# A two-layer Mamba kernel on one core: lead-in order, row gate, x_proj layout, third-tile B products and a third B slot

## The chip, the cores and the metric

One core of a Trainium2 chip. The time is device microseconds (us) of one execution. Before the change: 2136.84 us, the median of 3 runs (2130.63 to 2139.29).

## The reference

The input is 8 images of 96 channels and 32x32 places, f32. Layer 0 takes each of the 32 rows of an image as a sequence of 32; layer 1 takes the whole image as a sequence of 1024, forwards and backwards, and adds the two. Both are Mamba blocks with 192 inner channels and 16 states; a LayerNorm over channels follows layer 0 and precedes layer 1.

```
xz = u @ W_in                       # 96 -> 2 x 192: x and z
x  = silu(causal_conv4(x) + conv_b)
dt, B, C = split(x @ W_x)           # 192 -> 6 + 16 + 16  (x_proj)
delta = softplus(dt @ W_dt + b_dt)
h[t] = exp(delta[t] * A) * h[t-1] + delta[t] * x[t] * B[t]     # per channel, per state
y[t] = sum over states of h[t] * C[t], plus D * x[t]
out = (y * silu(z)) @ W_out
```

## The kernel before

**Tiling.** Images go in pairs. A pair's 2 x 192 channels are three tiles of 128 partitions: channels 0 to 127 of image 0, of image 1, and the last 64 of both (the third tile, k = 2). Twelve items, rows/forward/backward of four pairs, run in the order R0 R1 F0 B0 R2 F1 B1 R3 F2 B2 F3 B3. An item has 48 steps: 3 tiles x 16 states, each step over 1024 places.

**A step.** ACT makes exp(delta A) (`decay`, L620). The B row is spread over partitions and multiplied by u = delta x in one of two ways. In a *DVE step* PE multiplies a 0/1 selection matrix by the B rows in SBUF into PSUM (`b_ps`, L483; for k = 2 with the ready-made 128-column `sel_m`), and DVE multiplies by u (L784). In a *pool step*, listed in `BY_POOL`, SP loads the row 128 times from memory into one of `B_RING` = 2 slots (L432, L435), and POOL multiplies by u (L855). DVE runs the scan (L817). POOL multiplies the result by the C row that SP has spread into `c_ring` (L861, every step). PE adds the 16 states up in PSUM (`y_ps`, L495) through an identity matrix, 4 steps later; DVE then *takes* the tile out of PSUM and adds it to `yv` (L797). `yv` holds D x, which ACT wrote (L666).

**Jobs.** Everything else of an item is a job with a slot (a step number, `PREP`, `POST` and the like, L127 to L147) in the steps of the item before or after. Each engine's program is written out by `walk` (L360): in each step its phases in a fixed order, the jobs among them. So an engine that waits in a job holds up its later steps. Prep of an item: convolution (L542), silu, x_proj (`dbl`: one job for each half of the places, 96 output rows: B at 0, dt at 32, C at 64), its split into three bf16 parts (`split_hi` DVE L835, `split_mid` ACT L683, `split_lo` DVE L839), `bc_in` on SP (L407: 4 stores of B and C rows to memory, 6 gathers `dt_in`, 3 gathers `b_in`, each for both halves), dt products, softplus, u, and z with its gate silu(z). Post of a rows item: `gated` (POOL, L882: yv times silu(z), 3 per item), output product, LayerNorm. Post of a backward item: `gated`, output product, store.

**SP.** In each step SP issues a B load 6 steps ahead if that is a pool step (it waits until the scan of the pool step two before has freed the slot, L456), then the C load 3 steps ahead (it waits for the product 4 before, L444), then its jobs.

**Lead-in.** SP issues the loads in the order kept weights `wp` (897 KB), taps of layer 0 (288 KB), input weights of both layers (72 KB each), taps of layer 1 (288 KB), `w_dt` (216 KB), x of pair 0 (2 x 384 KB), x of pair 1 (2 x 384 KB). PE, ACT and DVE wait for the weights. After the first split DVE makes constants (L737: `sel`, `sel_m`, split `w_dt`, centred W_out, `w_skip`), and the first dt product follows them.

Of the kernel before, what the change touches and what calls it, by code (L numbers as in the profile page):

```python
# [10 lines left out]
DI = 2 * C  # L11
# [17 lines left out]
X_ROWS = C_AT + 2 * NS  # L29
# [50 lines left out]
SKIP_AT = 10  # L80


def fills_prep(kind, pair, at=None):
# [25 lines left out]
def fills_post(kind, pair, at=None):  # L109

    t = at or POST[kind]
    out = [(t["gated"][k], "gated", k) for k in range(TILES)]
    out += [(t["w_out"][c], "w_out", c) for c in range(4)]
    if kind == ROWS:
# [12 lines left out]
PREP = dict(xr=(0, 2, 4.5, 6.5, 8.5, 10.5), silu=(4, 4, 8.5, 8.5, 12.5, 12.5), skip=(14, 16, 16), dbl=(14.5, 18),  # L127
            dt=(25, 25, 34, 34, 30, 30), u=(26, 35, 31), z=(20, 22, 24, 24, 27, 27))
# [10 lines left out]
SECOND_ROWS = dict(xr=(12, 14, 16.5, 18.5, 20.5, 22.5), silu=(16, 16, 20.5, 20.5, 24.5, 24.5), skip=(26, 28, 30),  # L139
# [3 lines left out]
FIRST_IMAGE = dict(xr=(28, 29, 31, 32, 34, 35), silu=(30, 30, 33, 33, 36, 36), skip=(42, 43, 45),  # L143
# [10 lines left out]
def plan():  # L154
# [13 lines left out]
    now, later = load(0, -2) + load(1, -1) + [(CONSTANTS, "constants", ROWS, 0, 0)], []  # L168
# [45 lines left out]
def build_program(nc, x, wpack, out):  # L214
# [6 lines left out]
    with ExitStack() as ctx:  # L221
# [7 lines left out]
        sel_m = sb("sel_m", [C, NS, 2, P // 2], bf16)  # L229
# [12 lines left out]
        x_out = sb("x_out", [X_ROWS, 2, HALF])  # L242
        parts3 = sb("parts3", [SPLIT_ROWS, 2, 3, HALF], bf16)
# [30 lines left out]
        def y_name(kind, pair):  # L274
# [11 lines left out]
        s_sel, s_w, s_const, s_nega = sem("sel_made"), sem("weights_in"), sem("constants_ready"), sem("a_made")  # L286
        s_taps, taps_in = sem("taps_folded"), sem("taps_in")
# [20 lines left out]
        by_pool = [g % STEPS in BY_POOL[ITEMS[g // STEPS]["kind"]] for g in range(ALL_STEPS)]  # L308
# [38 lines left out]
        BC_LOADS, DT_LOADS = 16 * 3, 16 * len(DT_TERMS)  # L347
# [36 lines left out]

        @block.sync
        def _(sp):
            taps = lambda layer: wpack[0:C, _cols["taps", layer][0]:_cols["taps", layer][0] + TAPS * DI]
            sp.dma_start(wp[:, :], wpack[:, 0:NKEPT]).then_inc(s_w, 16)
            sp.dma_start(w_conv[:, 0, :, :], taps(0).rearrange("p (m c) -> p m c", m=TAPS)).then_inc(s_w, 16)
            for layer in range(2):  # L390
                at = _cols["w_xr", layer][0]
                sp.dma_start(a_ring[0:C, 0, layer * DI:(layer + 1) * DI], wpack[0:C, at:at + DI]).then_inc(s_w, 16)
            sp.dma_start(w_conv[:, 1, :, :], taps(1).rearrange("p (m c) -> p m c", m=TAPS)).then_inc(taps_in, 16)
            sp.dma_start(ring[0:DT_ROWS, 0:2, 0:3 * P],
                         wpack[0:DT_ROWS, _cols["w_dt", 0][0]:].rearrange("p (l c) -> p l c", l=2)).then_inc(s_w, 16)

            def job(name, kind, pair, i, unit):
                if name == "load":
                    dst = source(kind, pair)
                    if pair > 1:  # L400

                        if pair > 2:
                            landed(sp, "z", ROWS, pair - 1, 4, 5)
                        wait(sp, out_stored, 64 * (pair - 2))
                    for b in range(2):
                        sp.dma_start(dst[:, b, :], x[2 * pair + b]).then_inc(x_loaded[pair % 2], 16)
                elif name == "bc_in":  # L407
                    slot = parity(kind, pair)
                    sp.wait_ge(K["c_cut"][kind], 2 * (pair + 1))
                    wait(sp, g_ready, STEPS * (ordinal[kind, pair] - 1))  # L410
                    for h in range(2):
                        sp.dma_start(half(b_rows[slot].rearrange("b n t -> (b n) t"), h),
                                     x_out[0:B_ROWS, h, :]).then_inc(c_kept, 16)
                        sp.dma_start(half(c_rows[slot].rearrange("b n t -> (b n) t"), h),
                                     x_out[C_AT:X_ROWS, h, :]).then_inc(c_kept, 16)

                    landed(sp, "dbl", kind, pair, 0, 1)
                    both = lambda dst: dst.rearrange("p (j t) -> p j t", j=2)
# [45 lines left out]
        def _(pe):  # L464
            pe.wait_ge(s_w, 80)

            def pick(k, n):

                if k < 2:
                    return sel[:, k, n:n + 1].to_broadcast([C, P])  # L470
                return sel_m[:, n, :, :].rearrange("p b c -> p (b c)")

            def look_ahead(g):
# [8 lines left out]
                for j in range(2):  # L482
                    last = nc.tensor.matmul(half(b_ps[:, g % 2, :], j), pick(k, n), half(b_in[:, parity(kind, pair), :], j), start=True, stop=True)  # L483
                last.then_inc(b_ready, 1)

            def sum_half(g, j):
# [4 lines left out]
                kind, pair, k, _ = step_at(g)  # L491
                if kind == FWD and n == SKIP_AT:
# [3 lines left out]
                                 start=(n == 0), stop=(n == NS - 1)).then_inc(g_summed, 1)  # L496
# [53 lines left out]
            def job(name, kind, pair, i, unit):  # L550
                layer = LAYER[kind]
                k, j = i // 2, i % 2
                if name == "xr_first":
                    if i == 0:
                        if kind == ROWS:
                            pe.wait_ge(x_loaded[pair % 2], 32 * (pair // 2 + 1))
                        else:
                            pe.wait_ge(affine_done, 2 * (pair + 1))
                        if kind != BWD and pair == 0:
                            pe.wait_ge(s_taps, layer + 1)  # L560
# [22 lines left out]
                elif name == "dbl":  # L583
                    landed(pe, "silu", kind, pair, i, 2 + i, 4 + i)
                    w = by_batch("w_dbl", layer)
                    product(unit, X_ROWS, [(w[k], half(xs[:, k, :], i)) for k in range(TILES)])
# [3 lines left out]
                elif name == "w_out":  # L590
                    pe.wait_ge(gated_done[kind], 3 * (pair + 1))
# [129 lines left out]

        @block.vector
        def _(dve):
            dve.wait_ge(s_w, 80)
            nc.vector.memset(eps[:, :], EPS)

            def fold(layer):
# [227 lines left out]
```

## Time and profile before

| | us |
|---|---|
| median of 3 runs | 2136.84 |
| the profiled execution | 2136.97 |
| its span, first to last instruction | 2135.0 |
| busy: POOL / DVE / PE / ACT | 1938.6 / 1829.8 / 1814.8 / 1162.8 |
| first product of the steps begins (POOL L861) | 61.5 |
| last product of the steps ends | 2109.2 |

In the rows below times are us from the span's start. PE is the matrix products, PEld their weight loads, SP the queue that issues DMAs. An f32 product is issued as two passes. "[2.34 <-X]" is idle time of the engine just before the row, and what ended it.

### The profile page before, as it was taken

What the parts mean: (1) busy time and instruction counts of PE and PEld (TensorE: products, weight loads), DVE (VectorE), ACT (ScalarE), POOL (GpSimd) and SP (SyncE); (2) the same over time, 40 slices, a digit from 0 to 9 for tenths busy, and PEclk for the clock granted to TensorE, in tenths of its full rate; (3) what the DMA queues carried; (4) which work ended last, traced back from release to release, by engine and by line L of the source; (5) the groups of instructions that cost most, each with busy time, mean ns of one, the idle gap of its engine ahead of it and who ended that gap; (6) DMA issues with size and microseconds to landing.
All of it is one profiled execution on the core that took longest, in us unless ns stands there. A gap on an engine that the chain in (4) does not pass through costs nothing. (4 is left out here: it accounts for less than half of the span.)

```text
span 2135.0 us, 16128 instructions
## 1 busy us (share of the span) xinstructions
PE 1814.8 (85%) x4474; PEld 705.1 (33%) x4474; DVE 1829.8 (86%) x1110; ACT 1162.8 (54%) x1206; POOL 1938.6 (91%) x852
## 2 busy tenths in 40 slices
PE   5797789897898899789889879879979878977777
PEld 2232233332333333233333333323334323333232
DVE  2888887876899988997799997998889998899994
ACT  2756465655746645645656745745575564453331
POOL 0998999897898999998999999899899999999996
PEclk9799999998999899999899989999999999988997
DMA  3567466555575866675665785685566576677673
GB/s 83 206 211 187 154 226 184 172 183 196 148 222 193 213 188 238 190 200 203 201 173 205 234 208 202 199 213 186 187 188 207 203 206 193 238 208 203 222 211 90
DMA packets 124454, 415.01 MB, mean 194 GB/s; under 512 B 18556, under 2 KB 22924, under 8 KB 124364
## 3 DMA queue, kind: packets, MB, share of 16 engines
q1 hardware_dynamic: 124364, 413.98, 64.1%
q8 instruction: 36, 0.59, 0.1%
q14 instruction: 54, 0.44, 0.1%
HBM read 403.48 MB, written 6.29 MB: 192 GB/s over the span
## 5 line engine op out<-in xcount | busy, mean ns | idle before, releaser
L861 POOL TENSOR_TENSOR ring<-ring,c_ring 128x1024 f32<-128x1024 f32 x576 | 1346.0, 2363 | 89.8 <-DVE ring L817 66.6
L495 PE MATMUL y_ps<-ring,wp 128*128 128x512 f32 x2304 | 1179.2, 629 | 53.8 <-DVE yv_fwd L797 26.8
L817 DVE TENSOR_TENSOR_SCAN ring<-a_ring,b_ps 128x1024 f32<-128x1024 f32 x392 | 895.5, 2284 | 33.2 <-ACT a_ring L624 2.3
L495 PEld LDWEIGHTS y_ps<-ring,wp 128*128 128x128 f32 x2304 | 452.2, 200 | 540.4 <-issue 418.4
L817 DVE TENSOR_TENSOR_SCAN ring<-b_ps,b_ring 128x1024 f32<-128x1024 f32 x184 | 417.1, 2274 | 64.9 <-POOL b_ring L855 31.3
L624 ACT ACTIVATE a_ring<-delta_ab,wp 128x1024 f32<-128x1024 f32 x240 | 271.8, 1140 | 183.7 <-DVE ring L817 183.2
L855 POOL TENSOR_TENSOR b_ring<-u_ab,b_ring 128x1024 f32<-128x1024 f32 x144 | 341.0, 2368 | 28.5 <-DMA b_ring<-b_rows 28.3
L784 DVE TENSOR_TENSOR b_ps<-u_ab,b_ps 128x1024 f32<-128x1024 f32 x240 | 291.0, 1213 | 87.7 <-PE b_ps L483 81.4
L617 ACT ACT_TABLE_LOAD x186 | 238.6, 1283 | 90.8 <-PE bank L518 37.5
L624 ACT ACTIVATE b_ps<-delta_ab,wp 128x1024 f32<-128x1024 f32 x144 | 160.4, 1115 | 213.0 <-DVE ring L817 212.6
L624 ACT ACTIVATE a_ring<-delta_m,wp 128x1024 f32<-128x1024 f32 x152 | 173.6, 1143 | 155.0 <-DVE ring L817 154.7
L483 PE MATMUL b_ps<-b_in,sel 96*128 96x512 bf16 x480 | 151.6, 399 | 73.7 <-DVE ring L817 73.0
L542 PE MATMUL bank<-x,w_conv 96*128 96x512 f32 (+12 forms) x576 | 204.2, 597 | 4.3 <-ACT xs L663 3.5
L784 DVE TENSOR_TENSOR b_ps<-u_m,b_ps 128x1024 f32<-128x1024 f32 x152 | 183.8, 1209 | 20.5 <-PE b_ps L483 20.5
L483 PE MATMUL b_ps<-b_in,sel_m 96*128 96x512 bf16 x304 | 99.6, 411 | 104.9 <-DVE ring L817 104.7
L483 PEld LDWEIGHTS b_ps<-b_in,sel 96*128 96x128 bf16 x480 | 42.8, 101 | 235.4 <-DVE ring L817 127.5
L542 PEld LDWEIGHTS bank<-x,w_conv 96*128 96x128 f32 (+1 forms) x576 | 71.3, 162 | 123.7 <-issue 111.8
L483 PEld LDWEIGHTS b_ps<-b_in,sel_m 96*128 96x128 bf16 x304 | 24.8, 103 | 223.5 <-DVE ring L817 176.2
L624 ACT ACTIVATE b_ps<-delta_m,wp 128x1024 f32<-128x1024 f32 x40 | 44.7, 1117 | 95.0 <-DVE ring L817 94.9
L855 POOL TENSOR_TENSOR b_ring<-u_m,b_ring 128x1024 f32<-128x1024 f32 x40 | 94.3, 2357 | 1.9 <-DMA b_ring<-b_rows 1.9
L542 PE MATMUL bank<-io,w_conv 96*128 96x512 f32 (+5 forms) x192 | 67.0, 596 | 12.5 <-DMA io<-x 12.2
L873 POOL TENSOR_TENSOR u_ab<-delta_ab,xs 128x1024 f32<-128x1024 f32 x8 | 18.8, 2355 | 55.1 <-ACT delta_ab L688 55.1
(75 smaller groups left out, 958.9 us busy)
## 6 DMA issues: line engine op xcount, KB each, us to landing
c_ring<-c_rows SPq DMA_DIRECT2D x384, 512.0 KB, 5.0
c_ring<-c_rows SPq DMA_DIRECT2D x384, 256.0 KB, 4.3
b_ring<-b_rows SPq DMA_DIRECT2D x144, 512.0 KB, 5.2
b_ring<-b_rows SPq DMA_DIRECT2D x80, 256.0 KB, 5.2
out<-io SPq DMA_DIRECT2D x16, 192.0 KB, 4.9
io<-x SPq DMA_DIRECT2D x6, 384.0 KB, 6.7
b_in<-parts SPq DMA_DIRECT2D x36, 64.0 KB, 2.1
dt_in<-parts SPq DMA_DIRECT2D x72, 24.0 KB
```

The lines of the kernel that those rows point to most:

```text
L483: last = nc.tensor.matmul(half(b_ps[:, g % 2, :], j), pick(k, n), half(b_in[:, parity(kind, pair), :], j), start=True, stop=True)
L495: nc.tensor.matmul(half(y_ps[:, :], j), ident, half(ring[:, g % RING, :], j), start=(n == 0), stop=(n == NS - 1)).then_inc(g_summed, 1)
L542: last = nc.tensor.matmul(o, w, m, start=(d == 0), stop=(d == TAPS - 1))
L617: nc.scalar.preload_act_table_set(name)
L624: nc.scalar.activation(dst, delta_of(kind, pair, k), ACT.Exp, scale=neg_a[:, LAYER[kind], m_of(k) * NS + n:m_of(k) * NS + n + 1]).then_inc ...
L784: nc.vector.tensor_tensor(b, u_of(kind, pair, k), b, ALU.mult).then_inc(b_used, 1)
L817: nc.vector.tensor_tensor_scan(out=h, data0=a, data1=b, initial=0.0, op0=ALU.mult, op1=ALU.add).then_inc(h_ready, 1)
L855: nc.gpsimd.tensor_tensor(b, u_of(kind, pair, k), b, ALU.mult).then_inc(b_made, 1)
L861: nc.gpsimd.tensor_tensor(r, r, c_ring[:, g % C_RING, :], ALU.mult).then_inc(g_ready, 1)
L873: nc.gpsimd.tensor_tensor(u, d, xs[:, i, :], ALU.mult).then_inc(u_done, 1)
```

## The change

1. **Lead-in.** The load order is taps 0, input weights 0, x of pair 0, `wp`, `w_dt`, then the rest. DVE folds the taps as soon as these two loads are in, and makes the constants while the convolution runs. PE runs `WARM` = 4 f32 products on a cleared tile first. The first tile's u is made by DVE, half of the first dt gathers is issued by ACT, and each table load stands ahead of the wait for `set_ready`.
2. **Row gate at the take.** In rows items PE adds D x to the sum as one more identity product, and the take multiplies by silu(z) in place of adding; the 12 row jobs `gated` go.
3. **x_proj stacked.** `dbl` 0 makes B and dt, `dbl` 1 makes C, each for both halves: half 0 in partitions 0 to 63, half 1 in 64 to 127, by 64-column products. One split does for both halves. `bc_in` now stands 3 slots earlier and issues 4 stores, 12 gathers `dt_in` and 6 gathers `b_in`, each for one half.
4. **Third tile's B.** Four 64-column products a DVE step (two images x two halves) in place of two with `sel_m`.
5. **B_RING 3**, in the room of `sel_m`, and new lists of pool steps: 186 in all (184 before), for R0 to B3: 16, 16, 14, 17, 15, 15, 17, 15, 15, 17, 13, 16.

```diff
-B_RING = 2
+B_RING = 3
-BY_POOL = {ROWS: (2, 6, 9, 10, 12, 16, 19, 21, 23, 26, 30, 31, 34, 38, 46),
-           FWD: (2, 5, 8, 9, 11, 14, 16, 17, 19, 22, 25, 30, 31, 39, 42),
-           BWD: (1, 2, 5, 6, 10, 16, 17, 20, 21, 25, 31, 35, 37, 41, 44, 47)}
+BY_POOL = {0: (0, 2, 6, 9, 10, 12, 16, 19, 21, 23, 26, 29, 30, 34, 38, 43),
+           1: (8, 9, 12, 14, 19, 20, 28, 29, 30, 33, 34, 36, 38, 41, 44, 46),
+           2: (2, 5, 8, 9, 11, 14, 16, 18, 19, 22, 23, 31, 39, 42),
+           3: (1, 2, 5, 6, 8, 12, 13, 16, 17, 20, 21, 24, 31, 37, 41, 44, 47),
+           ROWS: (2, 6, 9, 10, 12, 14, 19, 20, 23, 25, 30, 31, 34, 38, 46),
+           FWD: (1, 5, 8, 9, 11, 14, 16, 17, 19, 21, 25, 30, 38, 39, 42),
+           BWD: (1, 2, 4, 6, 7, 10, 16, 17, 20, 21, 25, 31, 35, 37, 43, 44, 47),
+           10: (5, 8, 9, 14, 16, 17, 19, 22, 25, 30, 31, 40, 42),
+           11: (1, 2, 5, 6, 10, 16, 17, 20, 21, 25, 28, 31, 35, 40, 41, 44)}
...
-    for j in range(2):
-        for n, name in enumerate(("dbl", "split_hi", "split_mid", "split_lo")):
-            out.append((at["dbl"][j] + n, name, j))
-    out.append((at["dbl"][1] + 4, "bc_in", 0))
+    for n, name in enumerate(("dbl", "split_hi", "split_mid", "split_lo")):
+        out.append((at["dbl"][0] + at["split"][n], name, 0))
+    out.append((at["dbl"][1], "dbl", 1))
+    out.append((max(at["dbl"][0] + at["split"][3], at["dbl"][1]) + 1, "bc_in", 0))
...
-                    for q, (g, _) in enumerate(DT_TERMS):
-                        sp.dma_start(both(dt_in[2 * RANK * q:2 * RANK * (q + 1), :]),
-                                     parts3[B_ROWS:SPLIT_ROWS, :, g, :]).then_inc(K["dt_loaded"][kind], 16)
-                    for g in range(3):
-                        sp.dma_start(both(b_in[B_ROWS * g:B_ROWS * (g + 1), slot, :]),
-                                     parts3[0:B_ROWS, :, g, :]).then_inc(K["bc_loaded"][kind], 16)
+                    for h in range(1 if ordinal[kind, pair] == 0 else 2):
+                        gather_dt(sp, kind, h)
+                    for h in range(2):
+                        for g in range(3):
+                            sp.dma_start(half(b_in[B_ROWS * g:B_ROWS * (g + 1), slot, :], h),
+                                         parts3[C_AT * h:C_AT * h + B_ROWS, g, :]).then_inc(K["bc_loaded"][kind], 16)
...
-            pe.wait_ge(s_w, 80)
+            pe.wait_ge(s_warm, 1)
+            for _ in range(WARM):
+                nc.tensor.matmul(bank[:, 0, :], xs[:, 2, 0:P], xs[:, 2, 0:HALF], start=True, stop=True)
...
-                    last = nc.tensor.matmul(half(b_ps[:, g % 2, :], j), pick(k, n), half(b_in[:, parity(kind, pair), :], j), start=True, stop=True)
+                    for row, rows, b in [(0, P, k)] if k < 2 else [(0, DM, 0), (DM, DM, 1)]:
+                        last = nc.tensor.matmul(half(b_ps[row:row + rows, g % 2, :], j), sel[:, b, n:n + 1].to_broadcast([C, rows]),
+                                                half(b_in[:, parity(kind, pair), :], j), start=True, stop=True)
...
+                if kind == ROWS and n == 0:
+                    pe.wait_ge(K["skip_done"][kind], 3 * pair + k + 1)
+                    nc.tensor.matmul(half(y_ps[:, :], j), ident, half(yv_of(kind, pair, k), j), start=True, stop=False)
...
-                    product(unit, X_ROWS, [(w[k], half(xs[:, k, :], i)) for k in range(TILES)])
+                    room(unit)
+                    for t in range(TILES):
+                        for h in range(2):
+                            last = nc.tensor.matmul(bank[C_AT * h:C_AT * (h + 1), unit % 2, :], w[t][:, C_AT * i:C_AT * (i + 1)],
+                                                    half(xs[:, t, :], h), start=(t == 0), stop=(t == TILES - 1))
+                    last.then_inc(produced[unit % 2], 1)
...
-                nc.vector.tensor_tensor(y, y, half(y_ps[:, :], j), ALU.add).then_inc(y_taken, 1)
+                if kind == ROWS:
+                    nc.vector.tensor_tensor(y, half(sz_of(kind, pair, k), j), half(y_ps[:, :], j), ALU.mult).then_inc(y_taken, 1)
+                else:
+                    nc.vector.tensor_tensor(y, y, half(y_ps[:, :], j), ALU.add).then_inc(y_taken, 1)
```

## Rows read from the trace of the kernel before

**Rows 1.** Busy time by engine in stretches: item R1, third tile of F1, start of convolution.

```profile
core 0: us, PE busy (x) PEld busy (x) DVE busy (x) ACT busy (x) POOL busy (x), PEclk, DMA share, GB/s
232.40:418.50 186.10, 158.48 (x384) 60.67 (x384) 153.19 (x93) 103.39 (x114) 169.22 (x74) 0.94 0.59 184
...
1056.20:1068.90 12.70, 12.70 (x35) 5.25 (x33) 11.62 (x8) 7.67 (x11) 12.70 (x7) 1.00 0.82 204
...
12.20:18.50 6.30, 6.30 (x8) 2.81 (x9) 0.00 (x0) 0.00 (x0) 0.00 (x0) 1.00 0.22 60
```

**Rows 2.** Who waited for whom: total us, times, longest; whole span.

```profile
POOL ring L861 <- DVE ring L817: 66.6, 50, 3.7
...
POOL b_ring L855 <- DMA b_ring<-b_rows: 30.2, 12, 8.2
...
PE bank L518 <- DMA dt_in<-parts: 31.3, 10, 9.7
...
POOL ring L861 <- DMA c_ring<-c_rows: 18.7, 8, 2.7
```

**Rows 3.** The same view, POOL alone, item R1 and then item F0.

```profile
POOL ring L861 <- DVE ring L817: 14.7, 11, 3.1
...
POOL ring L861 <- DVE ring L817: 17.9, 10, 3.7
```

**Rows 4.** Timeline of the lead-in: start, us, engine, line, what.

```profile
12.17 23.10 PE L542 MATMUL bank<-io,w_conv 96*128 96x512 f32 x64 [12.17 <-DMA io<-x]
...
42.34 1.42 DVE L839 TENSOR_TENSOR parts<-bank,parts 44x512 bf16<-44x512 f32 x2
...
50.77 1.04 PE L518 MATMUL bank<-dt_in,w_dt_parts 72*128 72x512 bf16 x2 [7.38 <-DVE wp L772]
...
61.52 2.35 POOL L861 TENSOR_TENSOR ring<-ring,c_ring 128x1024 f32<-128x1024 f32 x1 [2.44 <-DVE ring L817]
```

**Rows 5.** Groups by line and shape: count, busy us, mean ns, idle before.

```profile
L483 PE MATMUL b_ps<-b_in,sel_m 96*128 96x512 bf16 x304 | 99.6, 411 | 104.9 <-DVE ring L817 104.7
...
L542 PE MATMUL bank<-x,w_conv 96*64 96x512 f32 x168 | 41.7, 607 | 0.8 <-ACT xs L663 0.8
...
L882 POOL TENSOR_TENSOR yv_rows<-yv_rows,sz_rows 128x1024 f32<-128x1024 f32 x12 | 28.1, 2359 | 0.0
...
L494 PE MATMUL y_ps<-xs,w_skip 128*128 128x512 f32 x48 | 26.4, 633 | 0.0
...
L835 DVE TENSOR_TENSOR bank<-bank,parts 44x512 f32<-44x512 f32 x24 | 16.3, 680 | 53.9 <-ACT parts L676 53.9
```

**Rows 6.** Timeline of SP and POOL around one `bc_in`, in F1.

```profile
1021.59 2.35 POOL L855 TENSOR_TENSOR b_ring<-u_ab,b_ring 128x1024 f32<-128x1024 f32 x1
...
1035.50 2.36 POOL L861 TENSOR_TENSOR ring<-ring,c_ring 128x1024 f32<-128x1024 f32 x1 [2.34 <-DMA c_ring<-c_rows]
...
1022.09 0.38 SPq L412 DMA_DIRECT2D b_rows<-x_out  x1
...
1023.96 5.05 SPq L420 DMA_DIRECT2D dt_in<-parts  x6
1029.06 1.97 SPq L423 DMA_DIRECT2D b_in<-parts  x3
1031.07 0.58 SPq L432 DMA_DIRECT2D c_ring<-c_rows  x1
```

**Rows 7.** Weight loads where the first convolution goes from 128 to 64 columns.

```profile
27.22 0.19 PEld L542 LDWEIGHTS bank<-io,w_conv 96*128 96x128 f32 x1 [0.21 <-issue]
27.63 0.19 PEld L542 LDWEIGHTS bank<-io,w_conv 96*128 96x128 f32 x1 [0.21 <-issue]
28.50 0.20 PEld L542 LDWEIGHTS bank<-io,w_conv 96*64 96x64 f32 x4 [0.68 <-issue]
28.98 0.14 PEld L542 LDWEIGHTS bank<-io,w_conv 96*64 96x64 f32 x2 [0.28 <-issue]
29.41 0.14 PEld L542 LDWEIGHTS bank<-io,w_conv 96*64 96x64 f32 x2 [0.28 <-issue]
```

More of the change, by code:

```diff
@@ L80 @@
 SKIP_AT = 10
+WARM = 4
 def fills_prep(kind, pair, at=None):
@@ L111, in fills_post @@
     t = at or POST[kind]
-    out = [(t["gated"][k], "gated", k) for k in range(TILES)]
+    out = [(t["gated"][k], "gated", k) for k in range(TILES) if kind == BWD]
     out += [(t["w_out"][c], "w_out", c) for c in range(4)]
@@ L167, in plan @@
     z_jobs = lambda fills, them: [x for x in fills if (x[1] in ("z", "gate")) == them]
-    now, later = load(0, -2) + load(1, -1) + [(CONSTANTS, "constants", ROWS, 0, 0)], []
+    now, later = [(CONSTANTS, "constants", ROWS, 0, 0)], []
     first = dict(PREP, xr=(0, 1, 2, 3, 4, 5), silu=(2, 3, 4, 5, 6, 7), dbl=(12, 13), z=LATER_Z)
@@ L382, in walk, with gather_dt @@
                             phases[phase](g0 + s)
+        def gather_dt(eng, kind, h):
+            for q, (g, _) in enumerate(DT_TERMS):
+                eng.dma_start(half(dt_in[2 * RANK * q:2 * RANK * (q + 1), :], h),
+                              parts3[C_AT * h + B_ROWS:C_AT * h + SPLIT_ROWS, g, :]).then_inc(K["dt_loaded"][kind], 16)
         @block.sync
@@ L394, in _, with load_x @@
+            def load_x(pair):
+                for b in range(2):
+                    sp.dma_start(source(ROWS, pair)[:, b, :], x[2 * pair + b]).then_inc(x_loaded[pair % 2][b], 16)
+            sp.dma_start(w_conv[:, 0, :, :], taps(0).rearrange("p (m c) -> p m c", m=TAPS)).then_inc(conv_in, 16)
+            sp.dma_start(a_ring[0:C, 0, 0:DI], xr(0)).then_inc(conv_in, 16)
+            load_x(0)
+            sp.dma_start(wp[:, :], wpack[:, 0:NKEPT]).then_inc(s_w, 16)
             sp.dma_start(ring[0:DT_ROWS, 0:2, 0:3 * P],
@@ L395, in _ @@
                          wpack[0:DT_ROWS, _cols["w_dt", 0][0]:].rearrange("p (l c) -> p l c", l=2)).then_inc(s_w, 16)
+            sp.dma_start(w_conv[:, 1, :, :], taps(1).rearrange("p (m c) -> p m c", m=TAPS)).then_inc(taps_in, 16)
+            sp.dma_start(a_ring[0:C, 0, DI:2 * DI], xr(1)).then_inc(taps_in, 16)
+            load_x(1)
             def job(name, kind, pair, i, unit):
                 if name == "load":
[L399 to L404, printed above, removed]
@@ L405, in job @@
-                    for b in range(2):
-                        sp.dma_start(dst[:, b, :], x[2 * pair + b]).then_inc(x_loaded[pair % 2], 16)
+                    if pair > 2:
+                        landed(sp, "z", ROWS, pair - 1, 4, 5)
+                    wait(sp, out_stored, 64 * (pair - 2))
+                    load_x(pair)
                 elif name == "bc_in":
                     slot = parity(kind, pair)
-                    sp.wait_ge(K["c_cut"][kind], 2 * (pair + 1))
+                    sp.wait_ge(K["b_cut"][kind], pair + 1)
@@ L553, in job @@
                 if name == "xr_first":
[L554 to L560, printed above, removed]
+                    if i == 0 and kind != BWD and pair == 0:
+                        pe.wait_ge(s_taps, layer + 1)
+                    if kind == ROWS and i in (0, 2):
+                        pe.wait_ge(x_loaded[pair % 2][k], 16 * (pair // 2 + 1))
+                    elif i == 0:
+                        pe.wait_ge(affine_done, 2 * (pair + 1))
                     room(unit)
@@ L595, in job @@
                 elif name == "centre":
+                    if kind == ROWS and pair == 0 and i == 0:
+                        pe.wait_ge(s_const, 2)
                     pe.wait_ge(norm_done, 4 * pair + k + 1)
@@ L663, in job @@
                     empty(u, nc.scalar.activation(half(xs[:, k, :], j), src, ACT.Silu, bias=sm[:, m_of(k), 4:5]))
+                elif name == "bc_in" and ordinal[kind, pair] == 0:
+                    landed(act, "dbl", kind, pair, 0)
+                    gather_dt(nc.scalar, kind, 1)
                 elif name == "skip":
@@ L762, in constants @@
                 dve.wait_ge(s_sums, 2)
+                for m in range(2):
+                    nc.vector.tensor_scalar(w_skip[:, m, :], ident, small[1][:, m, 6:7], None, ALU.mult)
                 for v in range(2):
@@ L765, in constants @@
                 last.then_inc(s_sums, 1)
-                for m in range(2):
-                    nc.vector.tensor_scalar(w_skip[:, m, :], ident, small[1][:, m, 6:7], None, ALU.mult)
-                dve.wait_ge(produced[unit % 2], unit // 2 + 1)
-                nc.vector.tensor_scalar(w_centre, w_centre, col("ln")[0:C, 0:1], None, ALU.mult)
                 dve.wait_ge(s_sums, 3)
@@ L773, in constants @@
                 last.then_inc(s_const, 1)
+            dve.wait_ge(s_w, 32)
+            constants()
+            dve.wait_ge(taps_in, 32)
+            fold(1)
             def look_ahead(g):
```

137 lines of the change are left out of this document (68 added, 69 removed).

## The prediction, made before the changed kernel ran

> **What bounds the kernel now.** I read the busy times first: POOL is busy for 1938.6 of 2135.0 us, DVE and PE for about 1820. By item, R1 shows the pattern of the items that carry a rows post: POOL 169.2 of 186.1 us, PE 158.5, DVE 153.2 [rows 1]. So POOL is the nearest bound, and what it waits for comes next. Its waits [rows 2] are DVE's scan (66.6 us in 50 pieces), B rows by DMA (30.2 us) and C rows by DMA (18.7 us in 8 pieces). The waits for DVE lie mostly in R1 and F0 [rows 3]. In the third tile of F1 it is PE that has no idle time: 12.70 of 12.70 us [rows 1]. So: POOL in most stretches, PE (through DVE) in the third tile of items with much post.
>
> Before the steps, 61.5 us pass in which POOL has almost nothing to do [rows 4]. That stretch is a chain, and each piece of it counts in full.
>
> **The change, part by part.** The sum is made against the profiled execution, 2136.97 us, its span of 2135.0 and 1.97 around it, which is the median within 0.2 us.
>
> *Lead-in.* Through x of pair 0, 2601 KB land by 12.17 [rows 4], 0.214 MB a us. At that rate the new order has taps, input weights and x (1128 KB) by 5.3 us and `wp` and `w_dt` (2241 KB) by 10.5. PE's warm-up is 8 passes; the first 8 products of the run before took 6.30 us [rows 1], against 0.43 each later [rows 7], though the granted clock recorded there is 1.00, the 2.4 GHz level. From about 1.5 us it ends near 8. The convolution took 23.0 us [rows 4]; without the slow 8 (6.3 less 3.4) it takes 20.1 and ends at 28.1. Last silu 0.8 (estimate, as an L835 of 0.68 [rows 5] with its hand-over), two x_proj jobs of 6 pair slots x 0.43 = 2.6 each, then C copy, mid and lo at 0.68 each: the split is done at 36.1, before at 43.8 [rows 4]. SP's four stores wait for the C copy and end at 37.3. Six gathers on SP beside six on ACT at 0.62 (below) are 3.7, landing 1.8 at most (before: six from 43.8 at 0.84 to 50.77): dt product at 42.8, before at 50.77, where the constants ended the wait [rows 4]; they now lie beside the convolution. Step 0 becomes a pool step: `b_in` six x 0.47 to 43.8, its B row 4.4 on (as 1031.07 to 1035.50 for a C row [rows 6]), product 2.35, scan 2.3: first product near 53 in place of 61.5, taken as **-8 us**, bounds -4 (gathers at their old 0.84, slow passes stay) and -11 (gathers at 0.47).
>
> *Row gate.* 12 POOL jobs x 2.36 [rows 5] = -28.3. They lie in R1, F0, F1 and F2, where POOL is the bound for two tiles. Of the two more pool steps one (step 0) falls in POOL's idle lead-in: +2.4. **-26**, bounds 0 and -28. PE gets 48 more identity passes; the same number for `w_skip` cost 26.4 us [rows 5], 6.6 a rows item, hidden in PE's 27.6 idle us of R1 [rows 1]; uncovered, +26. The take multiplies instead of adding, same shape. It newly waits for the gate and PE for `skip_done`, both made an item earlier; queued behind them would be DVE's scans and PE's sums.
>
> *Third B slot.* SP's load of a pool step waits for the scan of the third pool step back, not the second. POOL's 30.2 us for B rows should go, except where DVE itself was late: F1 and F2 have one wait each near 8.2 [rows 2], and some 4 of each will be waited for DVE instead. **-22**, bounds 0 and -30.
>
> *SP's burst.* In F1 product 21 ended at 1021.6; SP was in `bc_in` from 1022.09 to 1031.07; the next C row came 4.4 later, and POOL, free at 1033.16, stood 2.34 us [rows 6]. Seven others look the same (18.7 in all). Now 22 DMAs follow each other instead of 13. Rows: stores 0.465 a step (four from 1022.09 to 1023.96), gathers 0.84 (5.05 for six), `b_in` 0.66 [rows 6]. A gather for one half is a plain block like a store. For `b_in`, 32 rows like a store, I take 0.465, so two halves in one cost 0.2 more; the 12-row gathers I put at 0.84 - 0.2 = 0.62. Burst 4 x 0.465 + 12 x 0.62 + 6 x 0.465 = 12.1 us, before 8.9. From the end of the last product before the burst POOL has four products and the B products between them: 11.6 us with one B product (B0, F1, B1, F2, B2 by the new lists at slot 19), 13.9 with two (R2, R3, F3). Stall 0.45 + 12.1 + 4.4 - 11.6 = 5.4 x 5, and 3.1 x 3: 36 in place of 18.7. **+17**, bounds +1 (all at 0.465) and +46 (0.84 and 0.66 stay). This is in POOL's path, as it is the bound there. What is queued behind is every C and B load.
>
> The Trainium skill speaks against this part: its page "DMA: Bandwidth & Descriptors", section "Rules for kernel authors", says to put many small transfers into one, as under 64 KB one pays mostly overhead. By it halving a gather saves nothing, and the sum is the first rival's.
>
> *dt and the lists.* PE stood 31.3 us for `dt_in`, longest 9.7 [rows 2]. `bc_in` comes 3 slots (10.5 us) sooner and its gathers end 2.5 us later in the burst: 8 us gained, so nearly all of that goes. It feeds DVE, for which POOL waited 17.9 in F0 and 14.7 in R1 [rows 3]. In R1 the old list has no pool step from 39 to 45, the new one has 41 and 44. I take 6 of F0, 7 of R1, 2 elsewhere. **-15**, bounds 0 and -40. The halved split (24 x 0.68 + as much becomes half: 16 us of DVE) is part of that room, not a term.
>
> *64-column products.* Pairs run side by side: 168 such passes of 607 ns take 41.7 us [rows 5], 0.43 a pair [rows 7]. So x_proj (24 passes for 12) and the third tile's B cost nothing more. What costs is going to and from 64 columns: from 27.63 to 28.50 there are two products of 0.39, leaving 0.09 [rows 7]. The Trainium skill's "TensorEngine Tiling (Array Packing)", section "Tiling Modes", says that changing the tiling mode drains the engine; the trace agrees, at 0.09 us. Two such in 148 third-tile DVE steps are 27 us of PE, of which only the 4 items without idle PE there (12 steps each, 9 us) could pay: **+3**, bounds 0 and +27.
>
> Sum: -8 - 26 - 22 + 17 - 15 + 3 = -51: **2086 us**.
>
> **The rivals.**
> *SP's burst at old prices* (0.15): 15.7 us; stalls of 9.0 x 5 + 6.7 x 3 = 65, so +46 for +17: 2115. For it: issue time hardly follows size (0.42 for stores, 0.84 for gathers of less). Against: the two-halves form is what gathers and `b_in` share.
> *POOL's freed time becomes waiting for DVE* (0.12): in R1, F0, F1, F2 DVE behind PE is next, the gates give nothing and the two 8 us waits stay: -8 + 2 - 14 + 17 - 15 + 3 = -15: 2122. For it: PE full in the third tile [rows 1]. Against: the gates lay in the first tile.
> *The waits go altogether* (0.10): -11 - 26 - 30 + 1 - 40 = -106: 2031. It needs both SP's lowest price and DVE never late.
> *Slower: 64-column products one after another* (0.06). The B products of a third-tile step go from 0.66 (99.6 / 152 [rows 5]) to twice that, 148 x 0.66 = 97 us; x_proj gets 12 x 5.2 = 62. Paid where PE is full: 4 x 12 x 0.66 = 32, half of the other 65, and five x_proj (26): +90, 2176. It decides once over 51 of the 159 are paid. Against it: rows 5 and 7, though they show f32 with 96 rows in, not bf16 or 128.
>
> **How the numbers follow.** The forecast has 0.55; 0.02 is left for what I don't see. A measurement of this kernel can tell about 0.5% (11 us) from no change. The forecast, most of the first rival, half of the second and all of the third are faster by more: 0.84. Same: 0.09. Slower: 0.07. Range 2045 to 2124: it takes in the first two rivals, and leaves out the third, the slower one and the far ends of the bounds.
>
> **What would show it.** Right: first product near 53; POOL busy about 1914; waits for B rows under 10 us; C-row waits about 36, each behind a burst of 12 us; hardly a wait for `dt_in`; pairs of 64 columns starting together in the B products. Wrong: bursts of 15 us or more, POOL's waits for DVE above 66, PE busy up by over 60 us.

## The result, and the profile after

The changed kernel takes 2148.34 us (median of 5 runs, 2144.69 to 2149.92), the kernel before on the same chip 2135.79 (5 runs). The ratio is 1.0061, interval [1.0048, 1.0074]: slower by 13 us where 51 less was forecast, and above the range. Every ratio below is to the kernel before on the same chip, and a difference between two kernels is the difference of their ratios, times 2135 us, since they ran on different chips.

The page's busy times of the changed kernel:

```profile
span 2144.7 us, 17077 instructions
...
PE 1867.0 (87%) x4966; PEld 691.2 (32%) x4966; DVE 1815.2 (85%) x1083; ACT 1153.9 (54%) x1182; POOL 1914.5 (89%) x842
```

POOL is busy for 1914.5 us, just as the row gate's removal should make it, and yet the span has grown. So POOL waits more. Its waits, and PE's for `dt_in` (total us, times, longest; the line numbers are those of the new kernel):

```profile
POOL ring L898 <- DMA c_ring<-c_rows: 79.6, 11, 10.1
...
POOL ring L898 <- DVE ring L848: 74.8, 58, 4.5
...
PE bank L534 <- DMA dt_in<-parts: 5.2, 3, 2.6
...
POOL b_ring L892 <- DMA b_ring<-b_rows: 4.9, 2, 2.9
```

Against [rows 2], two waits went as forecast: B rows 30.2 to 4.9, PE's for `dt_in` 31.3 to 5.2. The wait for DVE grew a little (66.6 to 74.8). The wait for C rows grew from 18.7 to 79.6 us: 61 us, by far the largest change and the place to look for the loss. It stands at SP's burst, the unbroken row of DMAs that `bc_in` issues, here in F1, the counterpart of [rows 6] (timeline of SP and POOL: start, us, engine, line, what):

```profile
1009.57 0.32 SPq L447 DMA_DIRECT2D c_ring<-c_rows  x1
1010.00 0.35 SPq L428 DMA_DIRECT2D b_rows<-b_out  x1
...
1011.81 9.19 SPq L394 DMA_DIRECT2D dt_in<-parts  x12
...
1019.87 2.35 POOL L898 TENSOR_TENSOR ring<-ring,c_ring 128x1024 f32<-128x1024 f32 x1
...
1021.04 3.73 SPq L438 DMA_DIRECT2D b_in<-parts  x6
1024.82 0.58 SPq L447 DMA_DIRECT2D c_ring<-c_rows  x1
...
1029.66 2.35 POOL L898 TENSOR_TENSOR ring<-ring,c_ring 128x1024 f32<-128x1024 f32 x1 [7.45 <-DMA c_ring<-c_rows]
...
1035.32 2.35 POOL L898 TENSOR_TENSOR ring<-ring,c_ring 128x1024 f32<-128x1024 f32 x1 [3.31 <-DMA c_ring<-c_rows]
```

From the first store at 1010.00 to the next C load at 1024.82, SP issues nothing that POOL can use: 14.8 us, before 9.0 [rows 6]. A gather for one half takes 9.19 / 12 = 0.77 us where one for both took 0.84. POOL runs out of C rows and stands 7.45 us, then 3.31 more. From the C load's issue to POOL's product it is 4.8 us, before 4.4 [rows 6]: the row comes late because it is issued late.

The lead-in in a few steps, against [rows 4]:

```profile
6.96 6.72 PE L558 MATMUL bank<-io,w_conv 96*128 96x512 f32 x16
...
12.95 0.35 ACT L637 ACTIVATE wp<-wp 128x32 f32<-128x32 f32 x2 [10.94 <-DMA ring<-wpack]
...
15.45 15.19 PE L558 MATMUL bank<-io,w_conv 96*128 96x512 f32 x48 [1.77 <-ACT xs L690]
...
39.49 4.72 SPq L394 DMA_DIRECT2D dt_in<-parts  x6
...
44.25 3.88 SPq L438 DMA_DIRECT2D b_in<-parts  x6
...
45.66 1.01 PE L534 MATMUL bank<-dt_in,w_dt_parts 72*128 72x512 bf16 x2 [6.43 <-issue]
...
57.26 2.36 POOL L898 TENSOR_TENSOR ring<-ring,c_ring 128x1024 f32<-128x1024 f32 x1
```

The first product of POOL stands at 57.26 in place of 61.52. The convolution starts early, but ACT still waits for the kept weights and `w_dt` until 12.95, so PE waits for the first silu from 13.68 to 15.45; and the DMAs at the end are dearer than I put them (4.72 and 3.88 us for 3.7 and 2.8). In the other traces with this lead-in and step 0 on POOL the first product stands between 54.2 (experiment 3) and 60.7 (experiment 11), so the gain of 4.3 us is that of one execution.

The 64-column products, groups by shape (count, busy us, mean ns):

```profile
L495 PE MATMUL b_ps<-b_in,sel 96*128 96x512 bf16 x484 | 152.3, 397 | 75.3 <-DVE ring L848 72.5 <-DMA b_in<-parts 2.7
...
L495 PE MATMUL b_ps<-b_in,sel 96*64 96x512 bf16 x592 | 98.2, 414 | 102.2 <-DVE ring L848 101.8
...
L606 PE MATMUL bank<-xs,wp 128*64 128x512 f32 x288 | 66.9, 600 | 2.7 <-DVE parts L874 1.7 <-ACT xs L690 1.0
```

592 products of 64 columns cost 98.2 us, where 304 of 128 columns cost 99.6 [rows 5]: pairs run side by side, in bf16 too. x_proj's 288 products of 64 columns cost 66.9 us, its 144 of 96 columns 66.2 before. What going to and from 64 columns costs doesn't stand in these groups; experiments 7 and 12 show it in PE's total.

### The profile page after: what moved, and what is told of

It is laid out like the page before. It is cut to its first block and busy times, and to the rows that moved or that the text cites. A ratio compares the mean times of both kernels' runs of the same rounds, so it can differ in the third digit from the quotient of the medians.

```text
span 2144.7 us, 17077 instructions
## 1 busy us (share of the span) xinstructions
PE 1867.0 (87%) x4966; PEld 691.2 (32%) x4966; DVE 1815.2 (85%) x1083; ACT 1153.9 (54%) x1182; POOL 1914.5 (89%) x842
## 5 line engine op out<-in xcount | busy, mean ns | idle before, releaser
L898 POOL TENSOR_TENSOR ring<-ring,c_ring 128x1024 f32<-128x1024 f32 x576 | 1347.0, 2366 | 154.7 <-DMA c_ring<-c_rows 79.6
L511 PE MATMUL y_ps<-ring,wp 128*128 128x512 f32 x2304 | 1173.3, 626 | 46.9 <-DVE yv_fwd L828 18.7
L511 PEld LDWEIGHTS y_ps<-ring,wp 128*128 128x128 f32 x2304 | 432.4, 197 | 569.1 <-issue 459.1
L495 PE MATMUL b_ps<-b_in,sel 96*64 96x512 bf16 (+1 forms) x1076 | 250.5, 406 | 177.5 <-DVE ring L848 174.3
L651 ACT ACTIVATE a_ring<-delta_ab,wp 128x1024 f32<-128x1024 f32 x242 | 273.9, 1140 | 186.4 <-DVE ring L848 178.5
L892 POOL TENSOR_TENSOR b_ring<-u_ab,b_ring 128x1024 f32<-128x1024 f32 x142 | 335.7, 2364 | 4.9 <-DMA b_ring<-b_rows 4.9
L651 ACT ACTIVATE a_ring<-delta_m,wp 128x1024 f32<-128x1024 f32 x148 | 168.5, 1143 | 171.3 <-DVE ring L848 171.1
L495 PEld LDWEIGHTS b_ps<-b_in,sel 96*64 96x64 bf16 (+1 forms) x1076 | 64.6, 106 | 462.8 <-DVE ring L848 313.7
L892 POOL TENSOR_TENSOR b_ring<-u_m,b_ring 128x1024 f32<-128x1024 f32 x44 | 104.4, 2372 | 0.0
L690 ACT ACTIVATE xs<-bank,wp 128x512 f32<-128x512 f32 x72 | 47.4, 686 | 53.6 <-PE bank L558 53.1
L606 PE MATMUL bank<-xs,wp 128*64 128x512 f32 x288 | 66.9, 600 | 2.7 <-DVE parts L874 1.7
L534 PE MATMUL bank<-x,wp 96*128 96x512 f32 (+1 forms) x72 | 39.4, 667 | 7.9 <-POOL x L924 7.9
```

The lines of the kernel that those rows point to most:

```text
L495: last = nc.tensor.matmul(half(b_ps[row:row + rows, g % 2, :], j), sel[:, b, n:n + 1].to_broadcast([C, rows]), half(b_in[:, parity(kind, p ...
L511: nc.tensor.matmul(half(y_ps[:, :], j), ident, half(ring[:, g % RING, :], j), start=(n == 0 and kind != ROWS), stop=(n == NS - 1)).then_in ...
L534: last = nc.tensor.matmul(bank[0:rows, unit % 2, :], w, m, start=(n == 0), stop=(n == len(terms) - 1))
L606: last = nc.tensor.matmul(bank[C_AT * h:C_AT * (h + 1), unit % 2, :], w[t][:, C_AT * i:C_AT * (i + 1)], half(xs[:, t, :], h), start=(t == ...
L651: nc.scalar.activation(dst, delta_of(kind, pair, k), ACT.Exp, scale=neg_a[:, LAYER[kind], m_of(k) * NS + n:m_of(k) * NS + n + 1]).then_inc ...
L690: empty(u, nc.scalar.activation(half(xs[:, k, :], j), src, ACT.Silu, bias=sm[:, m_of(k), 4:5]))
```

## The experiments

The working theory after the result: SP's burst holds up the C rows and eats what the other parts give. The rivals: POOL's freed time was waiting for DVE anyway, and parts as the slots or lists are not worth what they were put at. Waits quoted are POOL's unless another engine is named.

**1. The burst cut into four pieces, in four slots.**

```diff
-    out.append((max(at["dbl"][0] + at["split"][3], at["dbl"][1]) + 1, "bc_in", 0))
+    for n in range(4):
+        out.append((max(at["dbl"][0] + at["split"][3], at["dbl"][1]) + 1 + n, "bc_in", n))
...
```

The pieces 0 to 3 are the stores, the gathers of half 0, those of half 1, and `b_in`.

> The changed kernel with bc_in cut into four jobs in four following slots: the 4 stores, the 6 gathers of half 0, the 6 of half 1, the 6 loads of b_in. The same 22 DMAs, but SP issues C and B loads between the pieces. Theory (SP's unbroken burst of about 15 us makes POOL stand for C rows, 79.6 us in the changed kernel): POOL's waits for C rows fall below 25 us and the time by 35 to 55 us from 2148, to some 2093 to 2113. Rival (POOL is not the bound there, DVE behind PE is): the waits for C rows fall as well, but POOL's waits for DVE rise by about as much, and the time falls by less than 15 us.

2102.55 us, ratio 0.9852 [0.9831, 0.9873]: 45 us off the changed kernel, for the same instructions. SP in F1 (timeline; C loads now stand between the pieces):

```profile
989.02 4.65 SPq L395 DMA_DIRECT2D dt_in<-parts  x6
...
994.74 0.42 SPq L450 DMA_DIRECT2D c_ring<-c_rows  x1
995.21 4.56 SPq L395 DMA_DIRECT2D dt_in<-parts  x6
999.81 0.51 SPq L450 DMA_DIRECT2D c_ring<-c_rows  x1
1000.37 3.73 SPq L441 DMA_DIRECT2D b_in<-parts  x6
```

And who waited for whom:

```profile
POOL ring L901 <- DVE ring L851: 90.1, 75, 4.5
...
POOL ring L901 <- DMA c_ring<-c_rows: 11.0, 8, 3.0
PE bank L537 <- DMA dt_in<-parts: 11.0, 4, 4.3
```

The C-row waits fall by 69 us, the time by 45: part comes back as waiting for DVE (74.8 to 90.1).

**2. The kernel before, with only its gathers issued for each half** (12 and 6 DMAs for 6 and 3).

```diff
-                    for q, (g, _) in enumerate(DT_TERMS):
+                    for h in range(2):
+                        for q, (g, _) in enumerate(DT_TERMS):
...
-                    for g in range(3):
+                    for h in range(2):
+                        for g in range(3):
```

> The kernel before with one thing of the change alone: the gathers and the b_in loads issued for each half by itself, 12 and 6 in place of 6 and 3. Theory of SP's burst: the burst goes from 8.9 to about 15 us, POOL's waits for C rows from 18.7 to 65 or more, the time up by 35 to 50 us, to 2170 to 2187. Rival: under 10 us, as the stalls are made good elsewhere.

2199.98 us, 1.0311 [1.0291, 1.0331]: this one part alone costs 66 us, more than the 35 to 50 expected. The burst in F1 lasts 15.1 us (SP from 1050.32 to 1065.44).

```profile
PE bank L519 <- DMA dt_in<-parts: 83.9, 12, 13.6
...
POOL ring L862 <- DVE ring L818: 70.0, 49, 8.5
...
POOL ring L862 <- DMA c_ring<-c_rows: 65.4, 9, 9.4
```

POOL waits 47 us more for C rows than before, and PE 53 us more for `dt_in`: the later DMAs of a burst are late for PE too. So the 66 us are not those of the C rows alone.

**3. The changed kernel with two B slots** (`B_RING = 2`).

> The changed kernel with two B slots again (B_RING 2). If the third slot gave what its waits say (30.2 us before, 4.9 after): waits for B rows rise to 25 to 40 us and the time by 10 to 25 us. Rival (the 8 us waits were DVE's lateness under another name): waits for B rows rise, POOL's waits for DVE fall, the time stays within 8 us.

2172.51 us, 1.0181 [1.0158, 1.0205]: 26 us more than with three. The lists here are the new ones, which came in with the third slot: the waits for B rows rise to 63.0 us, where the kernel before, with two slots and the old lists, had 30.2. So a part of the 26 us can be the lists' need of the slot; two slots with the old lists were not run in this kernel.

```profile
POOL b_ring L892 <- DMA b_ring<-b_rows: 63.0, 22, 8.3
...
POOL ring L898 <- DVE ring L848: 46.4, 33, 8.3
```

**4. The changed kernel with the old lists of pool steps.**

> The changed kernel with the pool steps of the kernel before (three lists, 184 steps). If the new lists are a loss (R1's late pool steps leave DVE waiting 14.3 us for u at the end of R1): the time falls by 10 to 20 us. If they are a gain, as the prediction took (7 us in R1): it rises by 5 to 15 us.

2150.6 us, 1.0079 [1.0057, 1.0101]; the interval holds the changed kernel's 1.0061, so neither a loss nor a gain of the expected size shows. The lists moved waits among C rows (61.2), DVE (84.8) and B rows (20.2), and not the time.

**5. Experiment 1, with the row gate back as POOL's job.**

```diff
-    out = [(t["gated"][k], "gated", k) for k in range(TILES) if kind == BWD]
+    out = [(t["gated"][k], "gated", k) for k in range(TILES)]
...
-                if kind == ROWS and n == 0:
-                    pe.wait_ge(K["skip_done"][kind], 3 * pair + k + 1)
-                    nc.tensor.matmul(half(y_ps[:, :], j), ident, half(yv_of(kind, pair, k), j), start=True, stop=False)
...
-                if kind == ROWS:
-                    nc.vector.tensor_tensor(y, half(sz_of(kind, pair, k), j), half(y_ps[:, :], j), ALU.mult).then_inc(y_taken, 1)
-                else:
-                    nc.vector.tensor_tensor(y, y, half(y_ps[:, :], j), ALU.add).then_inc(y_taken, 1)
+                nc.vector.tensor_tensor(y, y, half(y_ps[:, :], j), ALU.add).then_inc(y_taken, 1)
```

> The kernel of e1 (bc_in in four pieces) with the row gate undone: the 12 row gates are POOL's again (+28.3 us of POOL), the take adds, and PE's 48 identity passes (about 26 us) go. As the prediction took it (POOL is the bound in the items with a rows post): the time rises by 15 to 28 us from 2102.6, to 2118 to 2131. Rival (there DVE, behind PE, is the bound by now, as POOL's 90 us of waits for DVE in e1 suggest): within 8 us of e1, and POOL's waits for DVE fall by 20 us or more.

2096.62 us, 0.9819 [0.9796, 0.9843], beside 0.9852 without the POOL jobs: the rival, not the prediction's 15 to 28 us more. POOL works 28 us more (the page's busy times) and waits 35 us less for DVE (the waits):

```profile
PE 1833.5 (88%) x4918; PEld 678.3 (32%) x4918; DVE 1813.6 (87%) x1083; ACT 1153.5 (55%) x1182; POOL 1942.5 (93%) x854
```

```profile
POOL ring L890 <- DVE ring L840: 55.5, 47, 4.4
```

**6. Experiment 1 without PE's warm-up** (`WARM = 0`).

> The kernel of e1 without the four warm-up products. The prediction counted 3 us for them. Theory after the trace: the first products run slowly, but PE stood for ACT's first silu until 15.45 us anyway, since ACT waits for all kept weights (12.95 us), so nothing changes: first POOL product within 1.5 us of e1's 55.0. Rival: it comes 3 us or more later.

2104.2 us, 0.9853 [0.9834, 0.9872]; first product of POOL at 55.7 in place of 55.0. The convolution ends at 28.7 us without the warm-up and at 28.6 with it (experiment 1), so the warm-up gives nothing that shows.

**7. Experiment 1 with 128-column `sel_m` for 9 of the 16 states of the third tile**.

> The kernel of e1 with ready-made 128-column selection matrices for 9 of the 16 states of the third tile (as many as fit), 64-column pairs for the other 7. If going to and from 64 columns costs PE 0.09 us each and PE is in the path in the third tile: PE busy down by some 15 us, the time by 2 to 6 us. If it is hidden: no change within 4 us.

2097.33 us, 0.9821 [0.9801, 0.9840]. PE is busy for 1838.3 us in place of 1854.5. Of the 148 third-tile DVE steps 85 are spared two changes of mode: 85 x 2 x 0.09 us [rows 7] is 15 us, and 16.2 are seen. Experiment 12 looks at what such a sum can show. The time is 7 us lower, but the interval overlaps experiment 1's, so what of it counts stays open.

**8. The kernel before, its `bc_in` cut into three pieces** (stores, gathers, `b_in`) in its old slot and the two after.

> The kernel before with its bc_in cut into three jobs in three following slots (stores, gathers, b_in), nothing else. If C-row stalls of POOL cost what they last: 18.7 us of waits for C rows fall below 6 and the time by 8 to 16 us from 2133. Rival: the dt products wait longer for dt_in (31.3 us before) and eat it: within 6 us.

2155.02 us, 1.0094 [1.0071, 1.0117]: slower by 20. A miss. The C-row waits nearly go (18.7 to 3.4), but dt comes later:

```profile
POOL ring L864 <- DVE ring L820: 90.3, 70, 4.7
...
PE bank L521 <- DMA dt_in<-parts: 50.6, 11, 12.4
...
POOL ring L864 <- DMA c_ring<-c_rows: 3.4, 3, 1.8
```

Here dt had no time to spare, and cutting cost more there than it saved in C rows. That made the next experiments.

**9. Experiment 1 with the gathers ahead of the stores.** The pieces 0 to 3 are now the gathers of half 0, those of half 1, the stores, and `b_in`.

> The new kernel with the copies between tiles cut into four pieces as in the first experiment (2102.6 us there), the two gathers now ahead of the stores of C rows. Theory (SP's queue is what counts, and in the cut form dt comes a slot late): PE's four waits for dt_in, 11 us in the first experiment, fall below 4, waits for C rows stay near 11, and the time is 2097, from 2090 to 2102. Rival (the stores are wanted first): the C-row waits rise by 5 or more and the time is 2106 or above.

2090.46 us, 0.9788 [0.9768, 0.9809]: 14 us less again. One wait of PE for `dt_in` is left, of 1.0 us. C rows stay where they were, and POOL's waits for DVE fall from 90.1:

```profile
POOL ring L901 <- DVE ring L851: 81.6, 64, 4.5
...
POOL ring L901 <- DMA c_ring<-c_rows: 10.4, 10, 2.0
```

**10. Experiment 1 with 15 more pool steps** (R1: 1, 3, 5; F0: 13, 25, 28, 34; F1 and F2: 3, 12, 27, 33). The text below counts 19, with four in F3; but F3 has a list of its own, which the edit leaves as it was.

> The first experiment's form with 19 more steps whose product by B is POOL's: three in R1, four each in F0, F1, F2 and F3 (45 us of POOL at 2.36 each; PE is spared their B products and DVE their reading of them). Theory (what the row gate freed of POOL lies idle there behind DVE, and more work for POOL is what would have used it): POOL busy 1957, its waits for DVE fall from 90 to about 60, and the time is 2093, from 2083 to 2100. Rival (POOL's idle time there isn't at those steps, POOL is the bound again): its waits stay above 80 and the time is 2115 or above.

2099.13 us, 0.9828 [0.9806, 0.9850]. POOL is busy for 1948.4 us, 33.5 more than in experiment 1. Its waits for DVE fell to 59.3 as expected, the C-row waits rose to 19.5 and PE's for `dt_in` to 14.6; the time lies in the range of the theory and is also that of experiment 1 within the intervals. Inconclusive.

**11. Both of these.**

> Both edits in one: gathers ahead of the stores, and 19 more POOL steps. Theory: the two act on different waits (PE's for dt_in, POOL's for DVE) and add up: 2088, from 2078 to 2096. Rival: each fills the same slack, and the time is that of the better of the two alone, within 3 us.

2093.91 us, 0.9802 [0.9779, 0.9825]: no better than the gathers alone (0.9788), as the rival said. But the range of the theory, 2078 to 2096, holds this time too, so the run doesn't decide between the two. POOL is busy 1948.1 us, and no gain by it shows.

**12. The kernel before with the third B slot and the 64-column pairs alone.**

```diff
-B_RING = 2
+B_RING = 3
...
-                return sel_m[:, n, :, :].rearrange("p b c -> p (b c)")
...
+                    for row, rows, b in [(0, P, k)] if k < 2 else [(0, DM, 0), (DM, DM, 1)]:
```

> The kernel before with one part alone: a third slot of B rows, with the third tile's B by pairs of 64-column products, which makes the room for it. Theory (the third slot removes POOL's waits for B rows, and the pairs cost nothing): the B-row waits fall from 30.2 us to under 8, PE busy stays within 10 us of the kernel before, and the time is 2112, from 2105 to 2120. Rival (where DVE was late itself, a wait for DVE takes their place; or the pairs cost PE something): POOL's waits for DVE rise from 67 to 85 or more and the time is 2122 or above.

2130.43 us, 0.9975 [0.9958, 0.9992]: 5 us, not 24. A miss: the rival held, in its waits and in its time (2122 or above). The waits:

```profile
POOL ring L852 <- DVE ring L808: 105.6, 77, 5.4
...
PE bank L513 <- DMA dt_in<-parts: 23.3, 6, 9.6
```

No wait for B rows is left, and the wait for DVE has taken its place (66.6 to 105.6). PE's busy time also rises by 27.0 us (from 1814.8; the page's busy times), which I had not expected:

```profile
PE 1841.8 (87%) x4778; PEld 685.2 (32%) x4778; DVE 1828.0 (86%) x1108; ACT 1163.6 (55%) x1206; POOL 1939.2 (91%) x852
```

The B products' own groups rise by only 3 (152.2 and 102.2 us here). Two changes of mode in each of 152 third-tile steps at 0.09 us [rows 7] are 27.4. That this is so near to 27.0 is partly luck. Added up over all its groups by shape, PE has 2014.0 us before and 2018.9 here, so 5 of the 27 us are products that took longer. The other 22 are overlap between groups: 199 us before, 177 here, or 0.07 us a change. It fits that products which overlapped at their ends before don't when the mode changes between them. By the same sum 13 of the 16.2 us of experiment 7 are overlap. PE's busy time alone can't show this: for the same products it is 1841.1 us in experiment 9 and 1873.5 in experiment 3, while the overlap is 179.0 and 178.5.

**13. Experiment 9 with the row gate back on POOL.**

> The new kernel with the copies in four pieces, gathers first, and the row gate back on POOL (12 jobs of 2.36 us, 48 identity passes of PE fewer). Theory (the row gate frees POOL only for waiting on DVE, and costs PE passes in the items where PE feeds DVE): no slower than with the gate at the take, 2086, from 2080 to 2093; POOL's waits for DVE near 50 in place of 82. Rival (once dt comes in time DVE is less late, and POOL's 28 us count): 2103 or above.

2086.92 us, 0.9778 [0.9763, 0.9793]: the fastest, level with experiment 9 within the intervals, 2.2% under the kernel before. Waits for DVE go from 81.6 to 45.5:

```profile
POOL ring L890 <- DVE ring L840: 45.5, 42, 4.4
```

**14. The changed kernel, burst and all, with the row gate back on POOL.**

> The new kernel with its copies in one burst, and only the row gate undone. Theory (in the burst form as well the gate is worth nothing, since POOL's waits for DVE take its place): 2146, from 2138 to 2153, waits for C rows still 70 or more. Rival (the -26 of the prediction holds where the copies are in one burst): 2165 or above.

2141.46 us, 1.0031 [1.0016, 1.0045], so 6 us *less* than with the gate at the take, which the two intervals barely tell apart. The waits for C rows stay, those for DVE are lower:

```profile
POOL ring L887 <- DMA c_ring<-c_rows: 79.7, 11, 10.1
...
POOL ring L887 <- DVE ring L837: 42.4, 34, 5.3
```

**15. Experiment 9 with all four pieces three slots later**, near where `bc_in` was before.

> The new kernel with the copies in four pieces, gathers first, all of them three slots later in each item, at about the place that they had before. Theory (the earlier place is what took PE's waits for dt_in away, worth the 15 us of the prediction): PE's waits for dt_in come back to 25 or more from near none, and the time is 2106, from 2098 to 2116. Rival (DVE has slack before the third tile, and dt's place is worth nothing): 2095 or below, with the waits for dt_in at any size.

2142.18 us, 1.0034 [1.0019, 1.0048]: 53 us lost, over three times what the theory said. Burst-free, with hardly a wait for rows, this kernel is no faster than the kernel before: dt is late. (The stores and `b_in` come three slots later too, but PE's waits for `b_in` are 4.5 us, 7.0 in experiment 9.) The waits, and in the next fence the first dt product in F0, from the timeline of PE:

```profile
POOL ring L901 <- DVE ring L851: 130.9, 101, 5.5
...
PE bank L537 <- DMA dt_in<-parts: 54.4, 11, 12.3
```

```profile
528.67 1.03 PE L537 MATMUL bank<-dt_in,w_dt_parts 72*128 72x512 bf16 x2 [12.28 <-DMA dt_in<-parts]
```

The same product in experiment 9, and then in the changed kernel:

```profile
500.78 0.59 PE L537 MATMUL bank<-dt_in,w_dt_parts 72*128 72x512 bf16 x2
```

```profile
522.18 1.03 PE L534 MATMUL bank<-dt_in,w_dt_parts 72*128 72x512 bf16 x2 [2.65 <-DMA dt_in<-parts]
```

PE goes through its program in order: while it stands 12.28 us in a dt job, it makes no B products, DVE runs dry behind it, and POOL behind DVE. DVE's waits for PE's B products, in experiment 9 and here:

```profile
DVE b_ps L814 <- PE b_ps L498: 90.0, 75, 5.1
```

```profile
DVE b_ps L814 <- PE b_ps L498: 151.1, 91, 11.5
```

PE's 54.4 us show again as 61 us more there, and in POOL's column as 49 us more of waiting for DVE (81.6 to 130.9). POOL's u jobs also wait for delta, which comes from the dt products: 18.7 us for ACT, 1.8 in experiment 9.

## Why the prediction was wrong

**SP's burst: the step that failed.** It was put at 12.1 us and +17, and measured 14.8 us; the C-row waits rose by 61 (experiment 1 gives 45 us back without it, experiment 2 loses 66 with it alone). Two mistakes made it. The price: a gather for one half was put at 0.62 us because "A gather for one half is a plain block like a store", and took 0.77; `b_in` was put at 0.465 and took 0.62. The 8 bursts that were counted stalled POOL for 59.7 us, against 36 forecast, and 2.7 us of burst over 8 bursts is 22 of the 24 us between them. The count: there are eleven bursts, and I took eight. Seven of these had stalled POOL before; the eighth C-row wait of [rows 2] (2.2 us, at 172.6) ends before R0's burst begins (178.4), and F3's burst, which I counted, had cost no wait. The bursts in R0 and R1, which I left out, now cost 10.1 and 9.8 us, the two longest single waits; F0's costs none. The row had said it for the price: six gathers of 24 KB took 0.84 each while a store of 64 KB took 0.47 [rows 6], so bytes were not what set the price; I halved them and took a quarter off. The Trainium skill's "DMA: Bandwidth & Descriptors", section "Rules for kernel authors", says to coalesce small transfers, because one pays mostly overhead below 64 KB. The runs agree: experiment 2 does the reverse and costs 3.1%.

**The row gate: -26 forecast, nothing gained.** POOL's busy time fell by what was counted, 24 us net. But the time does not fall where POOL then waits for DVE: undoing the gate made no form of the kernel slower (experiments 5, 13 and 14). The step that failed is "they lie in ... where POOL is the bound for two tiles": an engine that is busy for 91% of an item with short waits for DVE in between [rows 1, 3] is not the bound alone. This is the second rival's mechanism. In experiments 10 and 11, where POOL gets more work instead, no gain shows either.

**The third slot: -22 forecast, near in size here, 26** (experiment 3, with the new lists), and its 4.9 us of remaining waits are as forecast. But it is not the slot's own worth: in the kernel before, with the old lists and together with the pairs, it gave 5 (experiment 12), and POOL's waits for DVE took the place of those for rows. How much of the difference is dt's, the lists' or the pairs' was not run.

**dt and the lists: -15 forecast.** The waits for `dt_in` went as forecast (31.3 to 5.2). The worth was too low: with the burst cut and the gathers first, three slots of place are 53 us (experiment 15). What the place gave with the burst in one piece was not run. The lists gave nothing (experiment 4).

**Lead-in: -8 forecast, -4.3 measured.** Inside its bounds (-4 to -11), with two causes that I missed: ACT's wait for the kept weights, and the DMA prices again. Against 61.5 the other traces put the term between -7 and -1. The warm-up gave nothing (experiment 6).

**64-column products: +3 of 27.** Of the 27 us of PE for changes of mode 22 are found (experiment 12), 0.07 us a change and not 0.09, and the pairs themselves are free; the fourth rival, one after another, is excluded by the group's 98.2 us. How much of the 27 is on the path isn't settled: 7 us came back for 16 of PE in experiment 7, with intervals that overlap.

**The rivals as a set.** I gave chances to the first and to the second as alternatives. The first came true nearly at its price (14.8 us for 15.7), and of the second the gates' part; its two waits of 8 us for B rows did not stay (4.9 us are left). They stand +29 and, for the gates, +28 above the forecast: 2086 + 57 = 2143, and 2148.3 was measured. The nearness is partly luck, as the terms don't add, but the chance of two failing at once was not on the list, and that is where the range broke.

**The whole account.** POOL can be held up by SP's C and B rows, by DVE behind PE behind dt, or by its own work, and these stand in for each other: take one away and a part of it, or nearly all, comes back as the next. The change took away the B rows' wait and dt's, and paid for it with a burst of 14.8 us. Without the burst all the parts together are worth 32 us (experiment 1), and the burst costs 45. With the burst cut and dt first, the same parts are worth 45 us (experiment 9).

## What to carry to other kernels

Price a queue by the DMAs it issues in a row, each at the measured time of its kind and not by its bytes, and compare the length of the longest row with the time that the ring behind it covers; if it is longer, cut the row into pieces with the urgent loads between, and put first the piece that someone will wait for. Before a term is booked for an engine, look at what it waits for in the same stretch: where the next engine is late as well, removing work or a wait gives little, and what a part is worth depends on the others (a third slot with the pairs: 5 us in the kernel before; taken from the changed kernel: 26). And rivals that don't exclude each other need a joint case.

## What was not expected of the hardware

The issue of a DMA on SP hardly followed its size. From one DMA to the next it took 0.77 us for 12 KB gathers of 12 rows (0.84 for 24 KB), 0.62 for `b_in` loads of 32 KB (0.66 for 64 KB), and 0.47 for 64 KB stores; the issue of a 512 KB broadcast of a C row alone took 0.32 to 0.58. In the lead-in, after PE's idle time from 13.68 to 15.45, the granted clock is a mean of 0.56 (between the 1.2 and the 2.4 GHz level) until 19.3, and 1.00 before and after; busy time by stretch, with the columns of [rows 1]:

```profile
6.96:13.68 6.72, 6.72 (x17) 2.84 (x16) 0.68 (x4) 0.71 (x3) 0.00 (x0) 1.00 1.03 274
15.45:19.30 3.85, 3.85 (x5) 1.60 (x6) 3.68 (x11) 0.43 (x1) 0.00 (x0) 0.56 0.05 17
19.30:23.40 4.10, 4.10 (x12) 1.89 (x10) 0.18 (x1) 0.69 (x1) 0.00 (x0) 1.00 0.00 0
```

Five products take 3.85 us there, twelve take 4.10 right after. In the same stretch the clock was 0.50 in experiments 11 and 14, after waits of 2.15 and 1.66 us, and stayed at 1.00 in experiments 1, 3, 4, 5, 7, 9, 13 and 15, after waits of 0.47 to 1.68 us; the length of the wait alone doesn't tell the two apart. The 48 products that follow the wait take 15.19 us here and 13.5 in those eight: in this execution the wait for ACT cost its 1.77 us and 1.7 more.
